# One-hot rows of a table lookup, made in batch order and turned on TensorE

## What was changed

- The ids of the 16 looked-up tables come in batch order, 128 rows to the partitions, in one load. VectorE splits them into the partition's number and the row in it, and compares four of them at a time with the numbers 0 to 127 (`match_ids`, one "chunk" = 4 lookups = 2 jobs).
- TensorE turns the four 128x128 results into a PSUM bank (`turn_by_row`), and ScalarE copies them to SBUF as one-hots (`keep_one_hot`).
- All 8 pairs are looked up in both tiles: 16 jobs in place of 12. The last three run after the last part of tile 0 is turned.
- The tables load on two queues, every second one from ScalarE's. The zeroing of `x_apart` moves from VectorE to ScalarE.

```diff
 HEAD = 2
 EACH = 8
-SECOND = 4
+SHIFT = 3
+CHUNK = 4
 WARM_UP = 12
+LATE = 3
...
-    part["near"] = -(np.arange(P, dtype=np.float32)[:, None] + (EACH - 1) / (2 * EACH))
+    part["place"] = np.tile(np.arange(P, dtype=np.float32), (P, 1))
...
-    jobs = [(0, i) for i in range(npairs)] + [(1, i) for i in range(SECOND)]
-    of_tile = [{f for t, i in jobs if t == tile for f in pairs[i]} for tile in range(HEAD)]
+    jobs = [(t, i) for t in range(HEAD) for i in range(npairs)]
+    nchunks = 2 * len(jobs) // CHUNK
+    assert nchunks * CHUNK == 2 * len(jobs) and 2 * npairs % CHUNK == 0
...
-        head_ids = in_room(len(jobs) * 2 * P)
-        one_hot = [in_room(2 * P) for _ in range(2)]
+        by_row = [in_room(CHUNK * P).rearrange("p (l n) -> p l n", l=CHUNK) for _ in range(2)]
+        one_hot = [in_room(CHUNK * P) for _ in range(nchunks)]
         picked = [in_room(2 * EACH * D) for _ in range(2)]
-        row_of = in_room(HEAD * NF).bitcast(I32)
-        row_mask = in_room(HEAD * NF * EACH).rearrange("p (t f c) -> p t f c", t=HEAD, c=EACH)
+        lookup_ids = in_room(HEAD * len(lookups)).bitcast(I32)
+        row_of = in_room(HEAD * len(lookups)).bitcast(I32)
+        place_of = in_room(HEAD * len(lookups)).bitcast(I32)
+        row_mask = in_room(HEAD * len(lookups) * EACH).rearrange("p (t f c) -> p t f c", t=HEAD, c=EACH)
...
+        hot_banks = [fresh[0], fresh[1], turned, misc, acc[:, 0, :], acc[:, 1, :], turned, misc]
...
-            def load_head_ids(i):
-                lo, hi = head_cuts[i:i + 2]
-                sp.dma_start(head_ids[:, lo:hi].bitcast(I32), ap["head_ids"][lo:hi].partition_broadcast(P))\
-                  .then_inc(s_head_ids[i], 16)
+            sp.dma_start(lookup_ids.rearrange("p (t l) -> p t l", t=HEAD),
+                         ap["lookup_ids"].rearrange("(t p) l -> p t l", p=P)).then_inc(s_lookup_ids, 16)
+            sp.dma_start(const[:, :], ap["const"]).then_inc(s_const, 16)
             def load_table(i):
                 sp.dma_start(tables[i], ap[f"tbl_{lookups[i]}"].rearrange("(p c) d -> p (c d)", c=EACH))\
                   .then_inc(s_table[i], 16)
-            load_head_ids(0)
-            sp.dma_start(const[:, :], ap["const"]).then_inc(s_const, 16)
-            for i in range(4):
+            for i in range(0, len(lookups), 2):
                 load_table(i)
-            load_head_ids(1)
-            for i in range(4, len(lookups)):
-                load_table(i)
-            load_head_ids(2)
...
+            def turn_by_row(chunk):
+                pe.wait_ge(by_row_ready, chunk + 1)
+                if chunk == 0:
+                    pe.wait_ge(s_const, 16)
+                if chunk >= 6:
+                    pe.wait_ge(one_hot_ready, chunk - 3)
+                for l in range(CHUNK):
+                    last = nc.tensor.transpose(hot_banks[chunk][:, l * P:(l + 1) * P], by_row[chunk % 2][:, l, :], cf("ident"))
+                last.then_inc(by_row_turned, 1)
             def look_up(at):
                 t, i = jobs[at]
-                pe.wait_ge(one_hot_ready, at + 1)
+                chunk = 2 * at // CHUNK
+                pe.wait_ge(one_hot_ready, chunk + 1)
                 for k in range(2):
                     rows = tables[2 * i + k].shape[0]
+                    l = 2 * at % CHUNK + k
                     if t == 0:
                         pe.wait_ge(s_table[2 * i + k], 16)
                     if at >= 2 and k == 0:
                         pe.wait_ge(picked_ready, at - 1)
                     last = nc.tensor.matmul(gram[:, at % 2, k * EACH * D:(k + 1) * EACH * D],
-                                            one_hot[at % 2][0:rows, k * P:(k + 1) * P], tables[2 * i + k],
+                                            one_hot[chunk][0:rows, l * P:(l + 1) * P], tables[2 * i + k],
                                             start=True, stop=True)
                 last.then_inc(lookup_done, 1)
...
-            for at in range(len(jobs)):
+            turn_by_row(0)
+            turn_by_row(1)
+            for at in range(len(jobs) - LATE):
+                if at % 2 == 0 and at // 2 + 2 < nchunks:
+                    turn_by_row(at // 2 + 2)
                 look_up(at)
-            pe.wait_ge(s_const, 16)
             for _ in range(WARM_UP):
                 nc.tensor.matmul(fresh[0][:, 0:P], cf("ident"), cf("ident"), start=True, stop=True)
             transposes(0)
             transposes(1)
+            for at in range(len(jobs) - LATE, len(jobs)):
+                look_up(at)
             pe.wait_ge(w_ready, 1)
...
-            act.wait_ge(s_const, 16)
-            def find_near(i):
-                lo, hi = head_cuts[i:i + 2]
-                act.wait_ge(s_head_ids[i], 16)
-                nc.scalar.activation(head_ids[:, lo:hi], head_ids[:, lo:hi].bitcast(I32), ACT.Abs, bias=cf("near"),
-                                     scale=1 / EACH).then_inc(near_ready, 1)
+            def load_table(i):
+                act.dma_start(tables[i], ap[f"tbl_{lookups[i]}"].rearrange("(p c) d -> p (c d)", c=EACH))\
+                   .then_inc(s_table[i], 16)
+            def keep_one_hot(chunk):
+                act.wait_ge(by_row_turned, chunk + 1)
+                nc.scalar.activation(one_hot[chunk], hot_banks[chunk][:, 0:CHUNK * P], copy).then_inc(one_hot_ready, 1)
...
-            for i in range(3):
-                find_near(i)
+            for i in range(1, 10, 2):
+                load_table(i)
+            keep_one_hot(0)
+            load_table(11)
+            load_table(13)
+            keep_one_hot(1)
+            load_table(15)
+            keep_one_hot(2)
+            keep_one_hot(3)
+            act.wait_ge(zeroed, 1)
+            for slot in range(2):
+                last = nc.scalar.activation(x_apart[:, slot, :, :].rearrange("p u c -> p (u c)"),
+                                            m_sum[:, HM - 1, 0:1].to_broadcast([P, STEP * QUAD * GI]), copy)
+            last.then_inc(zeroed, 1)
+            keep_one_hot(4)
+            keep_one_hot(5)
+            keep_one_hot(6)
             copy_fields(0, 0, CUT)
+            keep_one_hot(7)
             copy_fields(0, CUT, GOES)
             keep_transposes(0)
...
-            nc.vector.memset(x_apart[:, :, :, :], 0.0).then_inc(zeroed, 1)
             def find_rows():
-                nc.vector.tensor_single_scalar(row_of, ids[:, 0:HEAD, :].rearrange("p t f -> p (t f)"), EACH - 1,
-                                               ALU.bitwise_and).then_inc(rows_found, 1)
-                dve.wait_ge(rows_found, 1)
-                of = row_of.rearrange("p (t f c) -> p t f c", t=HEAD, c=1).to_broadcast([P, HEAD, NF, EACH])
-                row = cf("row").rearrange("p (t f c) -> p t f c", t=1, f=1).to_broadcast([P, HEAD, NF, EACH])
+                nc.vector.tensor_single_scalar(place_of, lookup_ids, SHIFT, ALU.logical_shift_right)
+                nc.vector.tensor_single_scalar(row_of, lookup_ids, EACH - 1, ALU.bitwise_and).then_inc(rows_found, 1)
+            def mask_rows():
+                n = len(lookups)
+                of = row_of.rearrange("p (t f c) -> p t f c", t=HEAD, c=1).to_broadcast([P, HEAD, n, EACH])
+                row = cf("row").rearrange("p (t f c) -> p t f c", t=1, f=1).to_broadcast([P, HEAD, n, EACH])
                 nc.vector.tensor_tensor(row_mask, of, row, ALU.is_equal).then_inc(masks_ready, 1)
-            def match_ids(at):
-                lo = at * 2 * P
-                dve.wait_ge(near_ready, 1 + len([c for c in head_cuts[1:3] if lo >= c]))
-                if at >= 2:
-                    dve.wait_ge(lookup_done, at - 1)
-                nc.vector.tensor_single_scalar(one_hot[at % 2], head_ids[:, lo:lo + 2 * P], 0.5, ALU.is_lt)\
-                  .then_inc(one_hot_ready, 1)
+            def match_ids(chunk):
+                if chunk >= 2:
+                    dve.wait_ge(by_row_turned, chunk - 1)
+                of = place_of[:, chunk * CHUNK:(chunk + 1) * CHUNK].rearrange("p (l n) -> p l n", n=1)
+                place = cf("place").rearrange("p (l n) -> p l n", l=1)
+                nc.vector.tensor_tensor(by_row[chunk % 2], of.to_broadcast([P, CHUNK, P]),
+                                        place.to_broadcast([P, CHUNK, P]), ALU.is_equal).then_inc(by_row_ready, 1)
...
             def look_up(at):
+                if at % 2 == 0 and at // 2 + 2 < nchunks:
+                    match_ids(at // 2 + 2)
                 pick(at)
-                if at + 2 < len(jobs):
-                    match_ids(at + 2)
                 keep_picked(at)
...
-            dve.wait_ge(s_ids, 16)
+            dve.wait_ge(s_lookup_ids, 16)
             find_rows()
+            dve.wait_ge(rows_found, 1)
+            match_ids(0)
+            mask_rows()
+            match_ids(1)
             dve.wait_ge(masks_ready, 1)
-            match_ids(0)
-            match_ids(1)
             for at in range(jobs_up_to(0, 0)):
                 look_up(at)
             turn_fields(0, 0)
```

(22 more changed lines are left out.)

## The computation

```python
e = jnp.stack([tbl_0[ids[:, 0]], ..., tbl_38[ids[:, 38]]], axis=1)   # [1024, 39, 32]
conv1 = einsum('bid,bjd,ijk->bkd', e, e, W1)        # W1 as [39, 39, 128]
hidden1, final1 = conv1[:, :64, :], conv1[:, 64:, :]
conv2 = einsum('bid,bjd,ijk->bkd', e, hidden1, W2)  # W2 as [39, 64, 128]
z = sum(concatenate([final1, conv2], axis=1), axis=2)
h = concatenate([z, dense_ctx], axis=1)
h = maximum(h @ W_top1 + b_top1, 0)
h = maximum(h @ W_top2 + b_top2, 0)
y = h @ W_top3
```

## The kernel as it stood

| what | value |
|---|---|
| time, median of 3 runs | 478.09 us (477.73 to 480.06) |
| the profiled execution's own time | 479.61 us |
| span of the profiled execution | 477.7 us |
| mean granted TensorE clock | 0.96 of full |
| TensorE matmul busy | 441.9 us (93%) |
| VectorE busy | 336.2 us (70%) |
| ScalarE busy | 318.3 us (67%) |
| GpSimd busy | 294.0 us (62%) |
| granted clock in 0-15, 15-20, 20-25 us | 1.00, 0.66, 1.00 |
| granted clock in 25-30, 30-35, 35-40 us | 0.66, 0.50, 0.81 |
| granted clock in 40-45, 45-50 us | 0.87, 0.50 |

### Its profile

One profiled execution on the slowest core, in us unless ns is written; L12 is line 12 of the kernel. 1 busy time (PEld: TensorE's weight loads), 2 busy tenths in 40 slices (PEclk: granted clock), 3 DMA queues, 4 the chain that ended last, 5 costly groups with the idle time before them and its releaser, 6 DMA issues.

```text
span 477.7 us, 7938 instructions
## 1 busy us (share of the span) xinstructions
PE 441.9 (93%) x2678; PEld 268.6 (56%) x2678; DVE 336.2 (70%) x541; ACT 318.3 (67%) x794; POOL 294.0 (62%) x292
## 2 busy tenths in 40 slices
PE   2667477999999999999999999999999999999997
PEld 1336133555755476656655575557555766565677
DVE  5667379777887796778766784778758877775731
ACT  1103234888589768877787858786887688767751
POOL 5777778777777777777777777777777710000000
PEclk9867599899999999999999999999999999999999
DMA  6492666566656663666466646665566646553300
GB/s 147 151 313 53 155 166 157 150 166 170 158 138 162 167 170 100 165 165 161 123 168 156 163 121 154 159 169 148 136 164 164 166 112 167 152 149 84 99 1 0
DMA packets 33463, 68.91 MB, mean 144 GB/s; under 512 B 11080, under 2 KB 18720, under 8 KB 33296
## 3 DMA queue, kind: packets, MB, share of 16 engines
q1 hardware_dynamic: 23936, 63.61, 50.0%
q0 software_dynamic: 9216, 4.74, 5.8%
q10 hardware_dynamic: 272, 0.07, 0.1%
HBM read 12.15 MB, written 0.00 MB: 25 GB/s over the span
## 4 chain that ended last, share of the span: by engine, by line
PE 83%; SPq 7%; DMA 3%; DVE 3%; issue 2%; ACT 1%; DVEq 0%
PE acc L368 40%; PE gram L397 16%; PE misc L407 8%; PE fresh L358 6%; SPq L277 3%; SPq L307 3%; PE turned L379 3%; PE misc L438 3%; PE misc L417 2%; DMA prod<-in_head_ids 2%; DVE prod L776 1%; PE misc L428 1%; PE misc L430 1%; DMA arrays<-xt 1%; PE gram L345 1%
## 5 line engine op out<-in xcount | busy, mean ns | idle before, releaser
L328 POOL DMA_INDIRECT x<-in_tbl,ids x288 | 293.8, 1020 | 90.7 <-issue 87.5
L368 PE MATMUL acc<-prod,w_pair 117*64 117x512 f32 (+1 forms) x896 | 213.8, 609 | 8.4 <-DVE prod L776 8.4
L776 DVE TENSOR_TENSOR prod<-xt,arrays 117x512 f32<-117x512 f32 (+1 forms) x256 | 167.2, 693 | 43.2 <-DMA arrays<-xt 42.6
L776 DVE TENSOR_TENSOR prod<-arrays 117x512 f32<-117x512 f32 x192 | 125.4, 694 | 66.1 <-DMA arrays<-xt 65.5
L368 PEld LDWEIGHTS acc<-prod,w_pair 117*64 117x64 f32 (+1 forms) x896 | 60.8, 138 | 115.1 <-issue 100.0
L397 PEld LDWEIGHTS gram<-x_apart,tok 128*103 128x103 f32 x504 | 67.2, 170 | 49.4 <-issue 49.4
L596 ACT ACTIVATE g_sum<-gram 32x192 f32<-32x192 f32 x305 | 86.9, 285 | 3.5
L397 PE MATMUL gram<-x_apart,tok 128*103 128x156 f32 x504 | 83.3, 309 | 3.5 <-ACT g_sum L596 3.5
L591 ACT ACTIVATE m_sum<-gram 64x320 f32<-64x320 f32 x126 | 53.2, 422 | 31.1 <-PE gram L397 28.5
L552 ACT ACTIVATE x_apart<-tok 32x312 f32<-32x312 f32 x128 | 59.6, 465 | 1.4
L563 ACT ACTIVATE xt<-fresh 117x512 f32<-117x512 f32 x64 | 35.0, 595 | 17.3 <-DVE prod L776 14.3
(11 more groups left out here) (67 smaller groups left out, 197.4 us busy)
## 6 DMA issues: line engine op xcount, KB each, us to landing
arrays<-xt SPq DMA_DIRECT2D x352, 156.0 KB
x<-in_tbl,ids POOLq DMA_INDIRECT x288, 3.7
prod<-in_tbl SPq DMA_DIRECT2D x16, 125.0 KB
w_layer<-in_w_layer SPq DMA_DIRECT2D x1, 1280.0 KB, 14.6
prod<-in_head_ids SPq DMA_DIRECT2D x1, 768.0 KB, 9.6
prod<-in_head_ids SPq DMA_DIRECT2D x1, 512.0 KB, 9.8
w_top<-in_W_top SPq DMA_DIRECT2D x1, 512.0 KB, 10.7
w_final<-in_w_final SPq DMA_DIRECT2D x1, 384.0 KB, 6.7
```

Of the source, the lines that this page charges most:

```text
L328: pool.indirect_dma_start(out=x[:, part % RING, i, :], out_offset=None, in_=ap[f"tbl_{f}"], in_offset=bass.IndirectOffsetOnAxis(ap=ids[:, ...
L368: last = nc.tensor.matmul(acc[g * HALF:(g + 1) * HALF, quarter % 2, :], w_pair[0:rows, k, :], prod[0:rows, quarter % 2, k, g * GT:(g + 1) ...
L776: nc.vector.tensor_tensor(prod[0:rows, quarter % 2, k, lo:hi], operands[0][:, lo:hi], operands[1][:, lo:hi], ALU.mult).then_inc(prod_ready ...
```

## Forecast, written ahead of the run

TensorE's gapless stretch from about 75 us was taken to bound the time, moved only by its start: 10.8 + 22 + 3.3 + 2.9 + 12.5 = 51.5 us against 43.07, some 8 us later, so 485 us, range 481 to 489.5.

## On the chip

Run time went up by 2.0%.

The changed kernel takes 489.12 us (median of 4 runs, 487.56 to 490.53). The kernel before took 479.07 us beside it (median of 4, 477.73 to 490.78). The ratio is 1.0204, 95% interval 1.0157 to 1.0251: 2.0% slower. The profiled execution took 487.56 us with a span of 485.7 us, 8.0 us more than the 477.7 us of before. Slow runs, over 1.5% above the fastest of the same kernel, are not in the ratios: one of before here (490.78 us) and one beside the experiments (485.64 us).

A forecast was written before the change was run, and what follows sets the result against it.

The forecast's parts named there:

- The order is serial, five waits of 2.5 us, 12.5 us in all: At jobs 2, 4, 6, 8, 10 VectorE waits for four transposes and a lookup: 2 us full clock, 3.3 half, 2.5 mixed.
- Work of VectorE: thirteen jobs, five compares, three turns, 28.2 us: VectorE up to tile 0's last turn: jobs about 1.7 us each (22), compares 0.66 each (3.3), turns 2.9 us.
- The first mask still starts near 10.8 us: VectorE's start: const must land first, a turn and a copy now stand between, yet the start stays near 10.8 us.
- What follows the turn of the last part keeps its length: After VectorE's turn of tile 0's last part: copies, transposes and array loads, until 69.30 us before, keep their length.
- The late jobs hide behind the loads of arrays: Three jobs ending some 12 us after the turn delay first-quarter products, which still end before second-quarter arrays land, at 26 us.
- Four pairs fewer to gather free an engine that bounds nothing: GpSimd gathers four pairs fewer, but it bounds nothing here; no gain in time was counted.
- The change removes VectorE's waits on the id copies: VectorE stood 9.4 us waiting for ids copied to all partitions; the change removes those 9.4 us.
- The size: Turn of tile 0's last part ends at 51.5 us, was 43.07: some 8 us later, less a little if clock stays high.

## Afterwards

### Why the prediction was right, and which of its terms were off

The main cause of the slowdown is the order in which the compares, turns and lookups are handed between VectorE and TensorE. For each pair of jobs VectorE compares the ids of a chunk (four lookups, which are one pair of jobs) two pairs ahead just before its mask of the pair's first job, and TensorE turns that chunk before it starts the lookup that the mask waits for. Five such waits, 1.62 to 2.92 us each, 12.3 us together, lie in the changed kernel between the first mask and the turn of tile 0's last part. With the lookup put ahead of the turn on TensorE, and nothing else changed, the kernel took 480.99 us in place of 489.12; with the compare made one job earlier on VectorE instead, 480.73; with five chunks turned twice, 493.93. Against the kernel before these are ratios of 1.0021, 1.0009 and 1.0283, where the changed kernel has 1.0204.

VectorE's time from the first mask to the end of that turn, in us. The waits are the bracketed idle times of the timelines; work is what is left of the stretch:

| | before | changed | lookup first | compare earlier |
|---|---|---|---|---|
| first mask starts | 10.77 | 13.02 | 12.74 | 13.15 |
| waits | 8.64 | 12.27 | 5.09 | 2.88 |
| work | 23.66 | 27.93 | 27.66 | 27.60 |
| turn ends | 43.07 | 53.22 | 45.49 | 43.63 |
| second quarter's products end | 76.87 | 84.66 | 78.08 | 76.33 |
| time (median) | 479.07 | 489.12 | 480.99 | 480.73 |

Point by point:

- *The order is serial, five waits of 2.5 us, 12.5 us in all.* Right: 12.27 us, but in part by luck. Three of the waits fell where the granted clock was 0.50 and took 2.91 to 2.92 us, one at 1.00 (16 to 20 us) 1.62 us, and one in a mixed stretch (45.3 to 47.2 us) 1.90 us. The prediction had 3.3 us at the lower level and 2 at the higher, both 0.4 us too high: the 1.30 us that it took for the lookup matmuls of a job hold a stop for a table (`22.65 0.30 PEld L345 LDWEIGHTS gram<-prod 125*128 125x128 f32 x2 [0.31 <-DMA prod<-in_tbl]`, in the kernel before), and those of two jobs in a row took 1.89 us at the higher level, 0.95 us a job. That more of the pairs met the lower level than the half that it counted made up for it. Four transposes took 0.66 us at the higher level and 1.11 at the lower, the first record of them 272 and 421 ns, so each further one (0.66 - 0.27) / 3 = 0.13 and (1.11 - 0.42) / 3 = 0.23 us, 1.8 times as long. The Trainium skill, TensorE: Matmul & The Clock Gate, section Back-to-back issue gap, puts the spacing of isolated matmuls of N columns at N / 1.2 ns at the lower clock and N / 2.4 + 2.5 ns at the higher; worked out from it, an estimate is 1.9 times as long for 128 columns. The trace agrees with that ratio; the spacings themselves are more than twice as long here.
- *Work of VectorE: thirteen jobs, five compares, three turns, 28.2 us.* Right: 27.93. Before, it was 23.66 with twelve jobs and compares of 256 elements of ready distances. These 4.27 us, the waits that grew by 3.63 (8.64 to 12.27) and the start that is 2.25 later make the 10.15 us.
- *The first mask still starts near 10.8 us.* Wrong: 13.02, 2.25 us late. 1.36 us of it is `const`, for which VectorE's wait ended at 7.66 us, not 6.30. The other 0.89 us is the way from there to the first mask, where the first lookup stood behind the turns of three chunks; the first two took 2.05 us. With the lookup ahead of the third the first mask started 0.28 us sooner, in an execution where `const` came no earlier.
- *What follows the turn of the last part keeps its length.* Wrong by 2.4 us the other way: from the end of that turn to the last product of the second quarter it was 33.80 us before and 31.44 after. 0.87 us of it is the way to the first load of `arrays`, with the clock at 1.00 and not at 0.50; the rest lies in the loads and products behind: the second pair of that quarter's products started 26.32 us after the turn before and 23.59 after. Why those loads came sooner stays open. So 10.15 us of delay became 7.8 at the end of the second quarter and 8.0 in the span.
- *The late jobs hide behind the loads of arrays.* Right: without them the kernel took 489.72 us. They ended 9.6 us after the turn of the last part, where the prediction had some 12.
- *Four pairs fewer to gather free an engine that bounds nothing.* Right: GpSimd was busy 9.4 us less (284.6 against 294.0) and the time did not fall.
- *The change removes VectorE's waits on the id copies.* Right, but it is not a gain even with the order mended: 8.64 us of such waits lay in this stretch before and none after, and yet the kernel with the order mended is no faster than before: 4 us of added work of VectorE, a first mask 2 to 2.4 us later and new waits of 1.6 to 3.6 us for gathers take them up.
- *The size.* The terms added up to 51.5 us for the end of that turn, 8.4 us late; the turn came at 53.22, by the start that was missed. That the 8.0 us of span stand so near the 8.4 is luck: the late start and the shorter way behind the turn, 2.25 and 2.4 us, cancel. The forecast of 485 us lies 4 us under the measured median, which is near the top of the range of 481 to 489.5; the profiled execution of the changed kernel, at 487.56 us, is 8.0 us over that of before at 479.61.

That the mended orders come to 0.2% and 0.1% over the kernel before is within their uncertainty of no difference. The clock rose with the order (granted 1.00 from 15 to 30 us with the lookup first, 0.50 to 1.00 in the changed kernel), and no run changes one without the other. The pairs give an estimate: at the higher level a pair waited 1.62 us in the changed kernel and not at all in the mended ones; where the turn took 1.12 us, as at the lower level, the wait was 2.92 us in the changed kernel and 1.26 (lookup first) and 1.25 us (compare earlier) in the mended ones. So the order is worth 1.6 to 1.7 us a pair at either level, some 8 us for five pairs, and the rest of the 12.3 us goes with the clock.

### What to carry to other kernels

When two engines hand work back and forth, write down for each the order of its instructions, and ask of every prefetch whether it stands ahead of the work that it is meant to hide behind. Work for two steps ahead that was queued *before* the present step was on the path here, however early it was meant to be. Put it behind the present step's own work on the engine that does that step, or have the other engine supply it early enough to be done before that step; either was worth 8 us here, with no instruction added or taken away. And before removing one wait, look for the next: with the order mended, VectorE ran into gathers that it had never had to wait for.

### What the runs showed of the hardware

- In all five kernels with the tables on two queues `ids` and `const` came later: the first gather started at 5.10 us in the changed kernel and at 3.65 before, and VectorE's wait for `const` ended at 7.66 and 6.30 us. `ids` has the same 156 KB and was issued at 0.74 us before and after, and took 3.9 to 4.1 us to land in the five, in place of 2.6. ScalarE's first table loads were issued from 0.75 us on, beside it and ahead of `const` (1.87 us). It fits that they share what moves them, but no run took the second queue away alone, and for `const` there is a rival: with the numbers 0 to 127 in it, it grew from 68.5 to 132 KB. The Trainium skill, DMA: Bandwidth & Descriptors, section Issuing engines are not separate DMA queues, says that transfers started by different engines run on the same 16 DMA engines, and that a second issuing engine saves only time at the issue. The trace has SyncE's last table load issued by 12.07 us, where it was 20.50, with eight table loads gone from its queue and the id copies replaced by one small load; that nothing else is saved no run here shows.
- The granted clock does not tell TensorE's rate at the start: in the changed kernel it reads 1.00 from 8.5 to 11.6 us, yet the first eight transposes, from 8.72 us on and after no other work of TensorE, took 2.05 us and 421 ns for most records, as long as at 0.50 later.
- Executions with the same work in another order had different granted clocks in the same stretch: from 20 to 30 us 0.75 and 0.50 (changed kernel), 1.00 and 1.00 (lookup first), 0.66 and 1.00 (compare earlier). With TensorE busy for 1.3 to 4.4 us of each 5 from 20 to 45 us (changed kernel), the price of a lookup and a turn in such a stretch is a range and not a number.
